# A drain order of its own behind the last scan of a Mamba and mixture-of-experts kernel, and gates moved up by one scan-product pair

### What does this kernel compute?

```python
h = rmsnorm(x) * norm_scale @ w_in                      # 256 -> 1024
xs, res = split(h);  res = silu(res)
xs = silu(causal_conv(xs, conv_w) + conv_b)
delta, B, C = split(xs @ w_xproj)
delta = softplus(delta @ w_dt + b_dt)
ys = scan(exp(delta * A), delta * xs * B)               # along each sequence
y = (einsum("blcn,bln->blc", ys, C) + xs * D) * res
x = layernorm(x + (x + y @ w_out))
n = rmsnorm(x) * norm_weight
shared = relu(n @ sw1 + sb1) @ sw2 + sb2
scores, idx = top_k(sigmoid(n @ router_w.T), 2)
w = scores / (sum(scores) + 1e-6)
routed = sum over the two experts of w * (relu(n @ ew1[e] + eb1[e]) @ ew2[e] + eb2[e])
out = layernorm(x + shared + routed)
```

### Which lines change?

- TensorE's two passes without scans are replaced by one list, LAST. In it the out-projection of the last tile stands ahead of U7, N6 and N7 of the tile before, and P stands right behind N0.
- ScalarE and VectorE take the parts of the drain in a fitting order: VectorE does the statistics of the last tile ahead of add_rows of the tile before.
- nbias gets two buffers, so that add_rows of one tile may come after the roots of the next.
- In the scan loop each of VectorE's four gates of a tile stands one pair of scan and product earlier: at (4, 3) in place of (5, 0), and so on.
- SyncE's 4 MB load of xall is issued after its first pass over two blocks of stage 3, and no longer ahead of the third and fourth load_block.

```diff
@@ -153,7 +153,7 @@
         st6 = sb("st6", [P, NSUB, 6])
         mv = sb("mv", [P, NSUB, 2])
         spread = sb("spread", [P, 3, 2, NSUB])
-        nbias = sb("nbias", [P, 2, NSUB])
+        nbias = sb("nbias", [P, 2, 2, NSUB])
         less_half = sb("less_half", [P, NSUBS])
         less_one = sb("less_one", [P, NSUB])
         nblk = sb("nblk", [P, E])
@@ -353,6 +353,10 @@
         PE_FIRST = [("T", 0), ("T", 1), ("I", 0), ("I", 1), ("C", 0), ("I", 2), ("C", 1), ("I", 3), ("C", 2), ("C", 3),
                     ("X", 0), ("D", 0), ("D", 1)]
 
+        LAST = ([("N", 5, NT - 2), ("O", 0, NT - 1), ("O", 1, NT - 1), ("U", 7, NT - 2), ("N", 6, NT - 2), ("N", 7, NT - 2)] +
+                [(use, i, NT - 1) for use, i in [("R", 0), ("R", 1), ("L", 0), ("U", 0), ("U", 1), ("N", 0), ("P", 0)]] +
+                [(use, i + d, NT - 1) for i in range(1, 7) for use, d in (("U", 1), ("N", 0))] + [("N", 7, NT - 1)])
+
         def pe_step(k, n):
 
             parts = tuple([(use, i, k + d) for use, i, d in part if 0 <= k + d < NT] for part in PE_STEPS[n])
@@ -360,10 +364,8 @@
                 parts[1].extend([("I", CH, 0), ("I", CH + 1, 0)])
             if k == 0 and n == 1:
                 parts = ([("I", CH + 2, 0)], [("I", CH + 3, 0)] + parts[0] + parts[1])
-            if k == NT:
-                parts = tuple([part for part in each if part[0] != "P"] for each in parts)
-                if n == 13:
-                    parts[1].insert(0, ("P", 0, NT - 1))
+            if k >= NT:
+                parts = ([], LAST if (k, n) == (NT, 0) else [])
             return parts
 
         ORDER = [(0, use) for use in PE_FIRST]
@@ -482,10 +484,10 @@
                 link.done(nc.gpsimd.tensor_tensor(spread[:, 2], spread[:, 0],
                                                   less_half[:, 0:2 * NSUB].rearrange("p (a s) -> p a s", a=2),
                                                   ALU.pow)).wait()
-                link.done(nc.gpsimd.tensor_tensor(nbias[:, 0], mv[:, :, 0], spread[:, 2, 0], ALU.mult))
+                link.done(nc.gpsimd.tensor_tensor(nbias[:, k % 2, 0], mv[:, :, 0], spread[:, 2, 0], ALU.mult))
                 link.done(nc.gpsimd.tensor_tensor(spread[:, 1, 0], spread[:, 0, 0], spread[:, 2, 0], ALU.mult)).wait()
-                nc.gpsimd.tensor_scalar(nbias[:, 0], nbias[:, 0], -1.0, None, ALU.mult).then_inc(nb_ready, 1)
-                nc.gpsimd.tensor_tensor(nbias[:, 1], spread[:, 1, 0], spread[:, 2, 1], ALU.mult).then_inc(n1_ready, 1)
+                nc.gpsimd.tensor_scalar(nbias[:, k % 2, 0], nbias[:, k % 2, 0], -1.0, None, ALU.mult).then_inc(nb_ready, 1)
+                nc.gpsimd.tensor_tensor(nbias[:, k % 2, 1], spread[:, 1, 0], spread[:, 2, 1], ALU.mult).then_inc(n1_ready, 1)
 
             def choose(k):
 
@@ -737,8 +739,6 @@
                 load_block(i, i)
             for h in range(2):
                 store_acc(NT - 1, h)
-            sp.wait_ge(acc_out, 16 * 2 * NT)
-            sp.dma_start(xall[:], acc_dram.rearrange("(t p) d -> p t d", p=P)).then_inc(x_back, 16)
             for i in range(2):
                 sp.wait_ge(T_done, i + 1)
                 sp.wait_ge(meta_done, i + 1)
@@ -753,6 +753,8 @@
                     load_block(i + 4, par)
 
             one_pass(0)
+            sp.wait_ge(acc_out, 16 * 2 * NT)
+            sp.dma_start(xall[:], acc_dram.rearrange("(t p) d -> p t d", p=P)).then_inc(x_back, 16)
             with sp.Fori(1, NBLK // 2 - 2) as t:
                 one_pass(t)
             load_up(NBLK - 2, 1)
@@ -885,7 +887,7 @@
                 for s in range(2 * i, 2 * i + 2):
                     row = xrow[:, k % 2, s, 0:D]
                     ins = nc.scalar.activation(row, row, ACT.Identity, scale=spread[:, 2, 0, s:s + 1],
-                                               bias=nbias[:, 0, s:s + 1])
+                                               bias=nbias[:, k % 2, 0, s:s + 1])
                 ins.then_inc(nrm_ready, 1)
 
             def read_nT(k, d):
@@ -935,12 +937,9 @@
             GATES_0 = {(1, 1): [(read_in, 0, 4)], (1, 2): [(read_in, 0, 5)], (1, 3): [(read_in, 0, 6)],
                        (2, 0): [(read_in, 0, 7)]}
 
-            LAST = {(14, 1): [(read_slots, -1)]}
-
             def parts(k, at):
-                more = GATES_0 if k == 0 else LAST if k == NT else {}
-                for part, d, *which in more.get(at, []) + ACT_STEPS.get(at, []):
-                    if 0 <= k + d < NT and not (part is read_slots and k == NT + 1):
+                for part, d, *which in (GATES_0.get(at, []) if k == 0 else []) + ACT_STEPS.get(at, []):
+                    if 0 <= k + d < NT:
                         part(k + d, *which)
 
             def keep_state(Q, r):
@@ -994,12 +993,25 @@
             for s in range(NSUB):
                 norm_row(1, s)
             act.wait_ge(s_neg, 2)
-            for k in range(NT + 2):
+            for k in range(NT):
                 for q in range(NQ):
                     for r in range(NR):
-                        if k < NT:
-                            decay(k, q, r)
+                        decay(k, q, r)
                         parts(k, (q, r))
+            read_slots(NT - 2)
+            relu_up(NT - 2, 6)
+            relu_up(NT - 2, 7)
+            normalize(NT - 1, 0)
+            normalize(NT - 1, 1)
+            read_nT(NT - 1, 0)
+            read_nT(NT - 1, 1)
+            read_logits(NT - 1)
+            one_more(NT - 1)
+            relu_up(NT - 1, 0)
+            relu_up(NT - 1, 1)
+            read_slots(NT - 1)
+            for i in range(2, UPS):
+                relu_up(NT - 1, i)
 
 
             def scale_rows(i, par):
@@ -1171,11 +1183,11 @@
                 dve.wait_ge(o_done, k * UPS + (h + 1) * PER_HALF)
                 dve.wait_ge(n1_ready, k + 1)
                 after(dve, acc_out, 16 * (2 * k + h))
-                nc.vector.scalar_tensor_tensor(out=ob[:, i, :], in0=xrow[:, k % 2, s, 0:D], scalar=nbias[:, 1, s:s + 1],
+                nc.vector.scalar_tensor_tensor(out=ob[:, i, :], in0=xrow[:, k % 2, s, 0:D], scalar=nbias[:, k % 2, 1, s:s + 1],
                                                in1=psS[:, i * O:(i + 1) * O], op0=ALU.mult,
                                                op1=ALU.add).then_inc(acc_done, 1)
 
-            DVE_STEPS = {(1, 0): [(gate, -1, 3)], (5, 0): [(gate, 0, 0)], (9, 0): [(gate, 0, 1)], (13, 0): [(gate, 0, 2)],
+            DVE_STEPS = {(0, 3): [(gate, -1, 3)], (4, 3): [(gate, 0, 0)], (8, 3): [(gate, 0, 1)], (12, 3): [(gate, 0, 2)],
                          (2, 2): [(residual, -1, 0)], (3, 0): [(residual, -1, 1)],
                          (3, 1): [(add_rows, -2, 1, 0)], (3, 2): [(add_rows, -2, 1, 1)],
                          (3, 3): [(stats, -1, 0), (stats, -1, 1)], (4, 0): [(stats, -1, 2)], (4, 1): [(stats, -1, 3)],
@@ -1184,15 +1196,9 @@
                          (14, 1): [(add_rows, -1, 0, 0)], (14, 2): [(add_rows, -1, 0, 1)]}
 
             def parts(k, at):
-                late = []
                 for part, d, *which in DVE_STEPS.get(at, []):
-                    if not 0 <= k + d < NT:
-                        continue
-                    if k == NT and part is add_rows and d == -1:
-                        late.append((part, k + d, *which))
-                    else:
+                    if 0 <= k + d < NT:
                         part(k + d, *which)
-                return late
 
             for k in range(NT):
                 for q in range(NQ):
@@ -1205,10 +1211,17 @@
                         output_step(k * NQ + q, r - 1)
                         parts(k, (q, r))
             output_step(NT * NQ - 1, 3)
-            late = []
-            for q in range(NQ):
-                for r in range(NR):
-                    late += parts(NT, (q, r))
+            gate(NT - 1, CH - 1)
+            for j in range(2):
+                residual(NT - 1, j)
+                stats(NT - 1, 2 * j)
+                stats(NT - 1, 2 * j + 1)
+            moments(NT - 1)
+            for i in range(2):
+                add_rows(NT - 2, 1, i)
+            prob_inverse(NT - 1)
+            best_scores(NT - 1)
+            best_experts(NT - 1)
 
 
             dve.wait_ge(s_c2, SETUP2)
@@ -1232,11 +1245,9 @@
             link.done(nc.vector.tensor_copy(block_row[:], bexp[:, 2, :]))
             link.done(nc.vector.tensor_copy(tail_row[:], base[0:1])).wait()
             nc.vector.tensor_scalar(block_exp[:], bexp[:, 0, :], float(E - 1), None, ALU.min).then_inc(table_ready, 1)
-            for part, *which in late:
-                part(*which)
-            for q in range(NQ):
-                for r in range(NR):
-                    parts(NT + 1, (q, r))
+            for h in range(2):
+                for i in range(2):
+                    add_rows(NT - 1, h, i)
             stage1_over(dve)
             dve.wait_ge(table_ready, 1)
             dve.wait_ge(s_eb2, 16)
```

### What did one profiled run look like?

The page is one execution under the profiler, slowest core; times in us unless marked ns, Lnnn a source line. Parts: engine busy times, 40 slices in busy tenths (PEclk is TensorE's granted clock), DMA queues, the critical chain, the costliest instruction groups (busy, mean ns, idle before and its releaser), DMA issues.

```text
span 1727.9 us, 24541 instructions
## 1 busy us (share of the span) xinstructions
PE 1482.0 (86%) x6945; PEld 966.8 (56%) x6946; DVE 1193.4 (69%) x2113; ACT 906.0 (52%) x1778; POOL 952.2 (55%) x590
## 2 busy tenths in 40 slices
PE   7486799989989989989989769759999999999970
PEld 3121235525525525526535325649999999999960
DVE  4489999999999999999999997213333333333327
ACT  4477666777766777665776553212333333333324
POOL 1677797798798798788788884211111111111115
PEclk9597898998998998989989889879999999999995
DMA  5833653455554544535535521674555555555538
GB/s 154 218 98 82 151 132 88 124 132 121 123 128 113 126 117 122 141 93 124 133 94 128 141 67 64 220 251 157 180 180 179 181 180 180 182 182 182 182 125 264
DMA packets 136951, 252.14 MB, mean 146 GB/s; under 512 B 15313, under 2 KB 68418, under 8 KB 136754
## 3 DMA queue, kind: packets, MB, share of 16 engines
q1 hardware_dynamic: 130402, 233.49, 48.2%
q0 software_dynamic: 6480, 17.83, 2.8%
HBM read 205.76 MB, written 45.51 MB: 145 GB/s over the span
## 4 chain that ended last, share of the span: by engine, by line
PE 52%; DVE 24%; ACT 11%; issue 7%; SPq 3%; DMA 2%; POOL 0%; DVEq 0%; ACTq 0%; POOLq 0%
DVE psH L1112 15%; PE psP L1541 14%; PE psH L1530 14%; PE psP L1371 6%; DVE big L1121 5%; PE psP L1360 4%; ACT psH L961 3%; PE psA L1469 3%; PE psP L1389 2%; PE psA L1450 2%; PE psP L1434 2%; SPq L708 1%; PE psA L1460 1%; PE psP L1406 1%; PE psP L1518 1%
## 5 line engine op out<-in xcount | busy, mean ns | idle before, releaser
L470 POOL TENSOR_TENSOR big<-big,B 128x2048 f32<-128x2048 f32 x128 | 578.5, 4534 | 103.0 <-PE psA L1469 52.8
L961 ACT ACTIVATE psH<-big,A_q 128x512 f32<-128x512 f32 x512 | 351.6, 690 | 145.7 <-DVE big L1121 121.6
L1112 DVE TENSOR_TENSOR_SCAN psH<-psH,big 128x512 f32<-128x512 f32 x256 | 311.5, 1217 | 52.6 <-ACT psH L961 32.8
L1121 DVE TENSOR_TENSOR big<-psH,C 128x512 f32<-128x512 f32 x512 | 343.1, 670 | 0.0
L1112 DVE TENSOR_TENSOR_SCAN psH<-psH,carry,big 128x512 f32<-128x512 f32 x256 | 326.2, 1274 | 12.7 <-ACT psH L961 12.7
L574 POOL DMA_INDIRECT con_dram<-eo,dest x71 | 68.1, 959 | 480.1 <-ACT eo L1020 472.2
L1530 PEld LDWEIGHTS psH<-nTb,ew_s 128*128 128x128 f32 x2272 | 266.0, 193 | 3.6
L1530 PE MATMUL psH<-nTb,ew_s 128*128 128x128 f32 x2272 | 266.2, 276 | 0.0
L1541 PE MATMUL psP<-big,hT 128*128 x1136 | 258.6, 381 | 1.0 <-DVE eb L1279 0.7
L1469 PE MATMUL psA<-big,gsum 128*32 128x512 f32 x1024 | 214.2, 673 | 39.3 <-DVE big L1121 38.1
L1541 PEld LDWEIGHTS psP<-big,hT 128*128 128x128 f32 x1136 | 211.4, 191 | 27.8 <-issue 1.8
(11 more groups left out here) (173 smaller groups left out, 1545.1 us busy)
## 6 DMA issues: line engine op xcount, KB each, us to landing
ew_s<-in_L_ffn_ew_dram SPq DMA_DIRECT2D x71, 1024.0 KB, 4.8
big<-ud_dram SPq DMA_DIRECT2D x128, 512.0 KB, 8.8
ud_dram<-ud SPq DMA_DIRECT2D x32, 512.0 KB
xb<-rows_dram SPq DMA_DIRECT2D x71, 130.0 KB, 2.1
B<-bc_dram SPq DMA_DIRECT2D x128, 64.0 KB, 5.6
C<-bc_dram SPq DMA_DIRECT2D x128, 64.0 KB, 6.0
big<-in_L_ffn_ew_dram SPq DMA_DIRECT2D x8, 1024.0 KB
big<-con_dram SPq DMA_DIRECT2D x16, 512.0 KB, 8.8
```

Of the source, the lines that this page charges most:

```text
L470: nc.gpsimd.tensor_tensor(X[:, Q % NX], rep[:, g % 2, 1], B4[:, f:f + 1, :].broadcast_to([P, NR, TC]), ALU.mult).then_inc(bx_ready, 1)
L961: nc.scalar.activation(psH[:, r, :], rep[:, g % 2, 0, r, :], ACT.Exp, scale=A_q[:, c, r, f:f + 1]).then_inc(dA_ready, 1)
L1112: nc.vector.tensor_tensor_scan(psH[:, r, :], psH[:, r, :], X[:, Q % NX, r, :], start, ALU.mult, ALU.add).then_inc(scan_done, 1)
L1121: nc.vector.tensor_tensor(X[:, Q % NX, r, :], psH[:, r, :], C4[:, f, :], ALU.mult).then_inc(hc_ready, 1)
```

### What were the times without the change?

| | |
|---|---|
| time, median of 3 runs | 1731.21 us (1726.0 to 1731.56) |
| profiled execution | 1729.91 us, its span 1727.9 us |
| TensorE busy | 1482.0 us (86%) |
| VectorE busy | 1193.4 us (69%) |
| ScalarE busy | 906.0 us (52%) |
| GpSimd busy | 952.2 us (55%) |
| mean granted TensorE clock | 0.907 of full speed |
| scan loop, from the first gates to the last product | about 110 to 1068 us of the span |
| drain, to the first transpose of stage 3 | 1068 to 1146.6 us |
| one group of eight U or N matmuls in the drain | starts 1.7 us behind the one before |
| landing of a 1 MB load of up weights, median from issue | 4.8 us |
| one block of stage 3 | 7.25 us |

### What happened to the run time?

Change in run time: -0.24%.

The changed kernel takes 1726.79 us (median of 20 runs, 1723.4 to 1730.24), the kernel before beside it 1730.87 us (20 runs). The ratio is 0.9976 with a 95% interval of 0.9968 to 0.9984: about 4 us faster, where 11.5 us were forecast. The median lies just inside the upper edge of the forecast range of 1711 to 1727 us, and the gain is less than half of what was forecast.

A forecast was written before the change was run, and what follows sets the result against it. The prediction had VectorE set the scan loop's pace and the drain be a serial chain. It summed 12.3 us (drain) + 1 (gates) - 2 (xall load) to about 11.5 us saved: 1719.5 us, range 1711 to 1727.

The forecast's parts named there:

- Step 1: In the drain: out-projection first 3.5 us, statistics ahead of add_rows 1.9 us, P behind only N0 6.9 us; 12.3 us gained.
- Step 2: In stage 3: moving the 4 MB load removes a 7.2 us wait but stalls block 5's weights; net 1 to 2 us lost.
- Step 3: In the scan loop: gates one pair earlier free TensorE about 1.8 us sooner, remove no VectorE work; 1 us gained.
- the rival mechanism: At the earlier gates: psY unfinished, 0.7 us waiting at each of 32 gates, 22 us lost, 1742 us; slower given 0.04.

### Why was the prediction wrong?

**What the kernel gained and lost.** The change made the kernel 4 us faster, not 11.5. The new drain gains about 11 us and the new place of SyncE's 4 MB load of xall takes about 9 of them back, where the forecast let it take 1 to 2: this is the step that failed. With that load alone moved the kernel took 1739.0 us against 1729.4, ratio 1.0055 (1.0034 to 1.0076). With everything else changed and the load at its old place it took 1717.0 us, ratio 0.9932 (0.9910 to 0.9955). The two sum to 2.3 us faster (-11.8 + 9.5), where 4 us were measured for all of it together, which the intervals allow.

**Step 1, the drain: right up to the table of blocks.** It was forecast that the out-projection ahead of U7 and N6, and the statistics ahead of add_rows, move the moments (mean and variance) up by 5.4 us, and P right behind N0 another 6.9 us, 12.3 in all. Counted from VectorE's last gate the moments came 5.9 us sooner and P 12.8 us sooner. Of this 10.7 us reached stage 3 in the changed kernel, and over all traces the stretch from last gate to first transpose is 63.5 to 65.2 us with the new drain and 75.9 to 76.4 us with the old. The forecast carried all 12.3 us through to stage 3. About 2 us got lost on the way, and they are SyncE's: it took 25.7 us in place of 23.5 us from the finished table to the last add_rows, over the two weight loads, the zero loop and the store; 1.3 us of it lie between the first weight load and the zero loop (3.1 us before, 4.4 after). Why it is slower there no run was made to show. Reading the wait of the last add_rows for the store of ob as the one that releases TensorE was right: it is the last wait in both kernels, 22.7 us before and 20.1 us after.

**Step 2, the load of xall: the term that was mis-sized.** The forecast took 7.2 us off for the wait that the load caused at the third transpose, added a stall of 7 to 9 us for block 5's weights and 1 us at a lower clock, and called the net loss 1 to 2 us (its terms give 0.8 to 2.8, and its whole sum 11.3 rather than 11.5). Measured, stage 3 became 8.8 us longer. The stall was right, 8.8 us, though its slack was 7.3 us and not 9. Two things were not.

- *The wait that was taken away did not come off in full.* Behind it another was hidden. Block 2's weights are loaded only after SyncE has waited for the metadata of block 1, the second block: at 1147.4 us in the changed kernel; TensorE, no longer held at the third transpose, now comes to block 2 before they have landed and waits 4.1 us. Before, the load of these weights went out at 1159.9 us and was needed at 1170.2, so that it showed nowhere. With this load issued ahead of that wait, stage 3 took 584.3 us in place of 590.1 and the kernel 1721.7 us.
- *Each stall also costs what the clock loses.* The 32 up matmuls of a block take 3.73 us in a steady stretch, 5.44 us behind the wait of 4.1 us and 6.58 us behind the wait of 8.8 us. The granted clock was 0.68 in the matmuls behind the short wait. It was 1.00 before the long wait, 0.75 in it and 0.55 in the matmuls behind it, a mean close to the lower of its two levels (1.2 and 2.4 GHz), and 1.00 again after. That is 1.7 and 2.9 us, where 1 us was counted. The Trainium skill, in "TensorE: Matmul & The Clock Gate", section "What's actually happening", says that the throttled clock is the default and that activity releases it; this trace agrees. In the kernel before, the wait of 7.2 us had such a tail too (5.17 us for the 16 down matmuls in place of 3.62), and it went away with it.

The rows of before that both points rest on: SyncE's load of block 2's weights, TensorE's 16 down matmuls behind the old wait, and its matmuls of block 2.

```profile
1159.93 1.53 SPq L721 DMA_DIRECT2D ew_s<-in_L_ffn_ew_dram  x2
...
1165.24 5.17 PE L1541 MATMUL psP<-big,hT 128*128 x16 [0.28 <-issue]
...
1170.24 3.73 PE L1530 MATMUL psH<-nTb,ew_s 128*128 128x128 f32 x32
```

The sum by rows (us): -7.2 - 1.6 for the old wait and its tail, +4.1 + 1.7 for block 2, +8.8 + 2.9 for block 5, and +0.6 for the first two blocks, whose 64 up matmuls took 9.19 us in place of 8.56: +9.3 us, where stage 3 as a whole took 8.8 us more. Without these waits and tails stage 3 is 572.5 us before and 572.6 us after, so little else of it changed.

**It is the 4 MB in one piece ahead of the weights, not the bytes as such.** The load of block 5's weights was issued 1.5 us behind the 4 MB and took 16.0 us to land, where 4.8 us is the median; TensorE came for it 7.3 us after its issue. With the same 4 MB in four loads, one in each of four passes, no wait for block 5's weights is left, stage 3 took 578.8 us in place of 590.1, and the kernel 1718.3 us. In the wait the DMA engines moved 378 GB/s, at which 4 MB are about 11 us; from issue to landing the load took 14.6 us, a little over the forecast 11 to 14. The weights landed 2.9 us behind it, which is what 1 MB takes at that rate (2.8 us): they went through after the 4 MB and not beside them. No run issued the weights or xall from another engine's queue, so whether that would have helped is open. The Trainium skill, in "DMA: Bandwidth & Descriptors", section "Queues, rings and completion order", says that each DMA engine takes the descriptors of one issuing queue in ring order; the 2.9 us agree with it.

**Step 3, the gates: about right, and open.** The forecast counted 1 us for the earlier gates, since VectorE never waits for TensorE in the scan loop. Moved up alone, the gates gave a ratio of 0.9993 (0.9982 to 1.0004); the changed kernel with its gates put back took 1728.4 us, ratio 0.9997 (0.9985 to 1.0009), where the changed kernel had 0.9976. The first says 1 us, the second about 3.5 us. The traces speak for the small one: TensorE's waits for gates fell from 28.0 to 18.1 us, but that was slack, as forecast. From first scan to last gate all eight traces take 953.6 to 954.3 us, with old and with earlier gates, once VectorE's waits for ScalarE's decay (41.7 to 47.2 us) and before the last gate (2.3 or 4.0 us) are taken off. Those for the decay are 43.1 us in the mean of five traces with the earlier gates and 45.2 us in that of three with the old ones, with ranges that overlap; whether the gates change them stays open. What the rival mechanism forecast, gates that find psY unfinished at 32 places for 22 us, did not happen: VectorE waits for TensorE before one gate only, the last one, 4.0 us where it waited 2.3 us; the kernel with its gates put back has the same 4.0 us, so the move of the gates is not its cause.

### What carries over to other kernels?

A wait taken away is worth only the distance to the next wait of the same engine. Before taking it off in full, look at when each later input of that engine was issued and what it waited for. A large load placed in a steady loop has to be set against the slack of the small loads behind it in the same queue; if it is longer than that slack, cut it into pieces. Count the slow stretch behind a stall with the stall itself.

### What did the runs show of the hardware?

- SyncE does not always get away in 0.4 us from issuing a load. The 1 MB load issued 1.5 us behind the 4 MB one held it for 6.71 us, and for 7.54 us in the kernel with block 2's weights first; such a load holds it 0.38 us otherwise. With 1 MB pieces ahead of it, it is 0.38 us again. So a long load can also hold back what SyncE would do next.
- Eight loads of 1 MB issued back to back, of the down weights behind the last scan, kept SyncE for 21.4 us, in this kernel and in the one before. That is 8.4 MB at 392 GB/s, about the rate of the DMA engines in the wait above (378 GB/s): there too issuing goes at the pace of the transfer.
